# Attention steps of a decoder layer: the same operations on four engines in another order

### What is the reference?

```python
def reference(x, fside_S2_0, ctx_2048, Wq, Wk, Wv, Wo, L0_xattn_k, w1, w2, w3):
    # x: 8 sequences of 128 rows, 256 wide; 16 heads of 16 over 4 key/value heads
    x = x + attn(layernorm(x), Wq, Wk, Wv, Wo)
    x = x + long_conv_gate(layernorm(x), L0_xattn_k, fside_S2_0, ctx_2048, ctx_2048, 8)
    x = x + bitlinear_ffn(layernorm(x), w1, w2, w3)
    return x

def attn(x, Wq, Wk, Wv, Wo):
    q, k, v = rope(heads(x @ Wq)), rope(heads(x @ Wk)), heads(x @ Wv)
    scores = einsum('bhqd,bhkd->bhqk', q, k) * scale + alibi
    weights = softmax(where(causal, -inf, scores))
    return merge(einsum('bhqk,bhkd->bhqd', weights, v)) @ Wo
```

### What was edited?

The calls within the loops over the steps are put in another order on TensorE, ScalarE, VectorE and GpSimd; `rope` now runs for the sequence three ahead in place of two. No operation is added or taken away, and no wait is changed within a function. At the end, the projection of sequence 5 stands ahead of the last maximum's transposition.

```diff
@@ block.tensor
             for s in range(1, B):
                 scores(s, 0)
                 t_m(s - 1, 1)
-                at_step(t_p, s - 2)
+                at_step(project, s - 3)
+                at_step(qkv, s + 5)
                 scores_t(s - 1, 1)
                 t_m(s, 0)
-                at_step(qkv, s + 5)
-                at_step(project, s - 3)
+                at_step(t_p, s - 2)
                 scores_t(s, 0)
+                scores(s, 1)
                 at_step(t_a, s - 2)
-                scores(s, 1)
                 values(s - 1)
                 if s < B - 1:
                     at_step(t_v, s - 3)
+            project(B - 3)
             t_m(B - 1, 1)
             t_p(B - 2)
             scores_t(B - 1, 1)
-            project(B - 3)
@@ block.scalar
             for s in range(1, B):
                 e_m(s - 1, 1)
+                if s > 1:
+                    at_step(hi_parts, s + 2)
+                at_step(e_qkv, s + 5)
                 e_m(s, 0)
                 exps(s - 1, 1)
-                at_step(e_qkv, s + 5)
-                at_step(hi_parts, s + 2)
+                if s == 1:
+                    hi_parts(3)
                 exps(s, 0)
+                at_step(mids, s + 2)
                 at_step(e_a, s - 2)
-                at_step(mids, s + 2)
                 e_pv(s - 1)
@@ block.vector
             for s in range(1, B):
+                if s > 1:
+                    at_step(lows, s + 1)
                 maxima(s, 0)
-                at_step(rope, s + 2)
                 if s == 1:
+                    rope(3)
                     stats1_of(6, 7)
                     moments1(4)
-                at_step(normalise, s - 2)
+                    rests(3)
                 at_step(residual2, s - 3)
                 at_step(moments2, s - 3)
-                at_step(rests, s + 2)
+                at_step(rope, s + 3)
+                at_step(normalise, s - 2)
+                if s > 1:
+                    at_step(rests, s + 2)
                 at_step(norm2, s - 3)
                 maxima(s, 1)
-                at_step(lows, s + 2)
@@ block.gpsimd
             for s in range(1, B):
+                at_step(v_copy, s + 3)
+                at_step(terms, s + 3)
+                at_step(rsqrt2, s - 3)
                 at_step(skip_sum, s - 4)
                 if s == B - 1:
                     products(0)
                     products(1)
-                at_step(rsqrt2, s - 3)
-                at_step(terms, s + 3)
-                at_step(v_copy, s + 3)
```

### Where does the old version spend its time?

The page is one execution under the profiler, slowest core; times in us unless marked ns, Lnnn a source line. Parts: engine busy times, 40 slices in busy tenths (PEclk is TensorE's granted clock), DMA queues, the critical chain, the costliest instruction groups (busy, mean ns, idle before and its releaser), DMA issues.

```text
span 208.3 us, 3675 instructions
## 1 busy us (share of the span) xinstructions
PE 187.6 (90%) x1249; PEld 120.5 (58%) x1249; DVE 170.4 (82%) x320; ACT 104.8 (50%) x205; POOL 98.3 (47%) x148
## 2 busy tenths in 40 slices
PE   7599998998888898799998999968999699979994
PEld 2255544554444554378877888853654375637683
DVE  0567975598998877489797999999999979999973
ACT  2368558667558444321059600306457557666651
POOL 5277305307172144358799998910175505371000
PEclk9999999999999999999999999999999789999999
DMA  6999660833706330011223332300000000000002
GB/s 187 350 408 397 212 127 2 129 66 60 131 0 126 69 60 3 2 50 50 76 79 95 93 93 76 101 0 0 0 3 2 2 25 28 0 25 0 28 26 74
DMA packets 25937, 16.95 MB, mean 81 GB/s; under 512 B 16448, under 2 KB 24768, under 8 KB 25920
## 3 DMA queue, kind: packets, MB, share of 16 engines
q1 hardware_dynamic: 25776, 16.19, 28.0%
q10 hardware_dynamic: 144, 0.53, 0.7%
HBM read 11.74 MB, written 1.05 MB: 61 GB/s over the span
## 4 chain that ended last, share of the span: by engine, by line
PE 35%; DVE 26%; issue 20%; POOL 12%; DMA 3%; ACT 3%; SPq 0%; POOLq 0%; DVEq 0%; ACTq 0%
PE ring L590 11%; DVE z L1122 4%; DVE oT L1125 4%; DVE nmax L1059 4%; PE pq_pproj L608 3%; POOL kv L1445 3%; POOL rot_b L1408 3%; DVE kv L1284 3%; DMA xs<-x 3%; PE pacc L632 3%; PE ring L457 3%; PE pacc L642 2%; PE ring L459 2%; PE ring L458 2%; PE pq_pproj L436 2%
## 5 line engine op out<-in xcount | busy, mean ns | idle before, releaser
L1445 POOL TENSOR_TENSOR kv<-vT,cT 128x512 f32<-128x512 f32 x32 | 33.7, 1077 | 0.8 <-PE ring L459 0.8
L1527 POOL TENSOR_TENSOR hv<-pT,hrc 128x1024 f32<-128x1024 f32 x6 | 11.4, 1903 | 31.2 <-DVE htop L1258 31.2
L457 PE MATMUL ring<-kv,toep 128*128 128x256 f32 x64 | 19.8, 391 | 2.7 <-DVE z L1122 1.8
L1059 DVE TENSOR_REDUCE nmax<-ring 128x8 f32<-128x1024 f32 x16 | 19.4, 1213 | 1.7 <-PE ring L369 1.7
L1122 DVE TENSOR_TENSOR z<-ring,cT 128x1024 f32<-128x1024 f32 (+1 forms) x17 | 19.6, 1151 | 1.0 <-PE ring L459 1.0
L1125 DVE TENSOR_REDUCE oT<-z 128x128 f32<-128x1024 f32 (+1 forms) x17 | 19.7, 1157 | 0.6
L458 PE MATMUL ring<-kv,toep 128*128 128x256 f32 x64 | 19.0, 379 | 0.0
L459 PE MATMUL ring<-kv,toep 128*128 128x256 f32 x64 | 19.0, 379 | 0.0
L1434 POOL TENSOR_TENSOR rs<-ve,half_neg 128x1 f32<-128x1 f32 x8 | 4.9, 618 | 29.9 <-DVE ve L1098 29.9
L788 ACT ACTIVATE pT<-ring 128x1024 f32<-128x1024 f32 x16 | 16.4, 1028 | 3.6 <-PE ring L391 3.6
L457 PEld LDWEIGHTS ring<-kv,toep 128*128 128x128 f32 x64 | 10.7, 189 | 6.8 <-issue 6.0
(11 more groups left out here) (186 smaller groups left out, 480.4 us busy)
## 6 DMA issues: line engine op xcount, KB each, us to landing
toep<-filt SPq DMA_DIRECT2D x32, 128.0 KB, 2.0
cT<-ctx_g SPq DMA_DIRECT2D x2, 512.0 KB, 7.8
w1f<-w1t SPq DMA_DIRECT2D x1, 1024.0 KB, 10.2
w2f<-w2t SPq DMA_DIRECT2D x1, 1024.0 KB, 12.3
w3f<-w3t SPq DMA_DIRECT2D x1, 1024.0 KB, 14.8
out<-res SPq DMA_DIRECT2D x8, 128.0 KB, 1.7
tab<-table ACTq DMA_DIRECT2D x1, 522.0 KB, 5.0
kv<-x_t SPq DMA_DIRECT2D x2, 256.0 KB, 5.7
```

The costliest lines, as they stand in the source:

```text
L457: mm(ring[:, slot, C:2 * C], toep[:, t % U, P:C], kvs[:, 0, :], start=True, stop=False)
L1059: V.tensor_reduce(nmax[:, u, heads], ring[:, 2 * r:2 * r + 2, :].rearrange("p g (i k) -> p (g i) k", i=GRP), AX.X, ALU.max, negate=True).t ...
L1445: Q.tensor_tensor(kv[:, t % NSLOT, :, :, :], vi, cj, ALU.mult).then_inc(sem("kv_ready"), 1)
```

### How long did it take before?

| | |
|---|---|
| time, median of 3 (lowest, highest) | 209.34 us (208.08, 209.79) |
| the profiled execution: time, span in the trace | 210.16 us, 208.3 us |
| busy of the span: PE / DVE / ACT / POOL | 187.6 / 170.4 / 104.8 / 98.3 us |
| granted TensorE clock, mean | 0.992 |
| busy in 49 to 57 us: PE / DVE / ACT / POOL | 6.77 / 7.60 / 4.58 / 3.62 of 8.00 us |
| busy in 97 to 154 us: PE / DVE / ACT / POOL | 53.24 / 53.73 / 20.65 / 39.90 of 57.00 us |

### What did the forecast say?

The prediction took VectorE to bound the full attention steps, busy 7.60 of 8.00 us from 49 to 57 us. Its terms, -2.7 - 1.0 - 1.0 + 1.7 = -3.0 us, gave 206.3 us, range 203.3 to 209.3.

### What happened to the run time?

The kernel now needs 1.3% less time.

The changed kernel takes 206.49 us, the median of 19 runs (205.13 to 208.98), against 209.31 us before in runs on the same chip (19 runs, 207.77 to 210.99): a ratio of 0.9874, with a 95% interval of 0.9846 to 0.9902. The ratio leaves out runs over 1.5% above the fastest of the same kernel, as three of the changed kernel are, so it is not the quotient of the two medians. The profiled execution took 207.29 us, with a span of 205.5 us in the trace.

A forecast was written before the change was run, and what follows sets the result against it.

The forecast's parts named there:

- Two waits, for the reciprocal root and for the projection, leave VectorE in the full steps: Steps after the first: root wait of 2.7 us in five steps and projection wait of 1.4 us go; 2.7 us counted.
- the gain could only come from idle time: Whole loop: no work is removed, so gain comes only from VectorE's idle time and the handovers at both ends.
- the way to a slower kernel: GpSimd's long operations hold VectorE 0.5 us more in six steps, step 1 delay 3.5 us: 211 us; slower by over 1%: 0.10.
- TensorE caps the last steps: Last steps: they come near TensorE's bound, so only 2.7 of 4.1 us of removed waits are counted.
- The early projection takes the residual's wait away: Steps after the first: the projection runs ahead of the first maximum, so the residual's wait of 1.4 us goes.
- A third wait, for the high parts of queries and keys, leaves step 2: Step 2: rests stops waiting 2.1 us for high parts made one step after their rope; 1.0 us counted, TensorE limits it.
- Step 1 loses 1.7 us to the moved copy of sequence 6: Step 1: the copy, waiting for a root until 32.19 us, now precedes maximum and exponential; second half some 1.7 us later.
- The projection of sequence 5 moves into TensorE's idle time ahead of the last transposed maximum: End of the loop: this projection of 1.13 us moves into 1.39 us of TensorE idle time, gaining 1.0 us.
- The work behind is unchanged and passes the gain on: Behind the loop: convolutions follow with the same work, so the 3.0 us gain should reach the end: 206.3 us.

### Why was the prediction right, though most of its terms were off?

The forecast was 206.3 us (203.3 to 209.3), faster by 3.0 us; the measured median is 206.49 us against 209.31 us, faster by 2.8 us. The main cause of the gain is that TensorE's new list and those of the other engines together take the waits out of steps 3 to 7, which shrank from 40.29 to 34.49 us. With TensorE's new list alone they took 41.84 us, with TensorE's old list under the other three new ones 41.78 us. With the moments put back right ahead of norm2, VectorE waited 3.3 us for the reciprocal root and 2.0 us for a transposition, and the steps took 36.56 us: 2.07 of the 5.80 us were gone. That kernel took 208.56 us, a ratio of 0.9991 (0.9957 to 1.0026) to the kernel before, though its lowest run, at full clock, was 207.14 us against 207.81. Most of what the steps won is spent again at both ends of the loop in the profiled run, 3.99 us of it in step 1.

- **Two waits, for the reciprocal root and for the projection, leave VectorE in the full steps: 2.7 of their 4.1 us.** The waits went, but the steps gained 5.80 us. VectorE's idle time fell by 2.05 us. The other part is busy time, 3.26 us beside one rope of 0.49 us that moved out. The prediction had held that the gain could only come from idle time. Small operations that had stood inside their own span for GpSimd stand less often: norm2 went from 942 to 731 ns in the mean, the cast and the subtraction behind a maximum from 268 and 321 to 172 and 168 ns. The prediction named these holds only as the way to a slower kernel and put the longest too low: one subtraction before had taken 0.99 us against 0.17, near six times its shortest time and not two to three. In these steps they went the other way. They did not vanish: VectorE is busy 170.4 us over the span in both kernels, and the held time now stands at the end of step 2 (one operation of 0.89 us instead of 0.22) and behind the last maximum (three operations, 2.6 us longer). What the holds are worth in steps 3 to 7 no run shows by itself.
- **TensorE caps the last steps.** Right: TensorE is busy 33.98 of 34.49 us in steps 3 to 7, and VectorE now waits for it, 1.8 us. Putting one transposition ahead of the scores again cost 1.28 us of these steps.
- **The early projection takes the residual's wait away.** Right in the trace, also with TensorE's new order alone, but it gains only with the other lists: with TensorE's alone the kernel took 208.62 us (208.05 us before), because normalise then waited 3.3 us for the later transposition. With TensorE's old order under the three other new lists VectorE waited 6.3 us for the projection, and the kernel took 218.57 us.
- **A third wait, for the high parts of queries and keys, leaves step 2, which gains 1.0 of its 2.1 us.** Wrong: step 2 took 7.98 us where it had taken 7.69. The wait for the high parts is gone from it, but VectorE now waits there for TensorE, whose work is unchanged: 0.97 us for a transposition at 42.80 us and 1.06 us for the second half's scores at 44.97 us. The last operation ahead of step 3 was held 0.67 us beside GpSimd's rope term as well. No run parts these.
- **Step 1 loses 1.7 us to the moved copy of sequence 6.** Right in kind, too small: 3.99 us. What it got wrong is that only the copy's delay was counted. That was sized well: with TensorE's old order under the three other new lists, at full clock, the second maximum came 1.41 us later behind the first than before the change; in the changed kernel it came 2.83 us later. The copy held TensorE idle for 2.28 us; then its granted clock fell from 1.00 to 0.50 (1.2 GHz) between 32 and 39 us, and the matmuls of that time took longer, two of the scores 1.03 us instead of 0.60. With the copy alone put back, step 1 took 9.09 us at a clock of 1.00, and the first convolution started 2.69 us earlier. So 2.97 us are the copy with its low clock; the other 1.02 us against the 8.07 us before come from the rest of the change.
- **The projection of sequence 5 moves into TensorE's idle time ahead of the last transposed maximum and gains 1.0 us.** Right by itself, wrong in the sum. With TensorE's new order alone, the stretch from the last maximum to the first convolution took 3.75 us, 0.89 us less than before. In the changed kernel it grew by 0.76 us. The projection is hidden, but skip sum and root had pushed two products of GpSimd behind that maximum, so four in a row held VectorE's cast and subtraction there 0.83 and 0.82 us too long. With the products moved away, these took 0.17 us each, the stretch 4.13 us (4.64 before the change), and the kernel 205.45 us.
- **The work behind is unchanged and passes the gain on.** Right for the work: 117.9 us from the first convolution to the end, in all five profiled kernels whose clock stayed at 1.00 there. The 119.53 us of the profile before hold a stretch at a clock of 0.57 (164 to 168 us); nine of thirteen later runs of that kernel had a mean clock of 0.999 or 1.000, with no room for one. The two profiles thus each hold one stretch at the low clock, in different places.

That the total came so near the forecast is luck. Up to the first convolution the two profiles differ by -5.80 + 3.99 + 0.29 + 0.76 - 0.45 = -1.2 us, where the forecast had 3.0 us, and the low clock behind it in the profile before makes up the other 1.6 us. For the orders without the clock, the lowest runs are the better measure: 207.77 us before and 205.13 us after, 2.6 us.

### What carries over to other kernels?

Where several engines run fixed lists, a reordering is one change of all lists: with the same new lists on the other three engines, TensorE's list made a difference of some 12 us (218.57 against 206.49 us), so price a move by what each other list has waiting at that point. Before moving an operation ahead of others, ask when its own last input arrives: one copy that waited 3.79 us held three engines. And a small operation of VectorE next to long ones of GpSimd had two prices here, 0.17 us or up to the 1.04 us of the long one; count where the long ones will land.

### What did the runs show of the hardware?

The Trainium skill, page "TensorE: Matmul & The Clock Gate", section "What's actually happening", says that TensorE's clock is halved or full by how busy the engine has been of late. The rows agree: 1.00 while the engine was busy 0.25 of 2.00 us (30 to 32 us), 0.50 from 34 to 38 us although it was then busy all the time. What had not been expected is that it fell here at all, behind a stretch in which TensorE stood idle 2.28 us (it did so in all four profiled kernels with this stretch, and not in one with 1.63 us and three with 0.36 us), that it does not fall in every run, and what it costs: of the 19 runs of the changed kernel three had a mean clock of 1.000 and took 205.13 to 205.30 us, seven had 0.991 or 0.992 and took 205.81 to 206.49 us, six had 0.983 and took 206.86 to 207.29 us, and three had 0.975 and took 208.75 to 208.98 us. Between 1.000 and 0.983 lie about 1.9 us of the same kernel's time, more than the 1.2 us between the lowest run with the copy put back and that of the changed kernel (203.97 and 205.13 us, both at 1.000). Nor was a median over a few runs free of it: the kernel before ran at 207.74 to 208.16 us in nine of thirteen runs of one call, at 0.999 or 1.000, and at 209.29 to 210.26 us in the four at 0.992.

The second is the price of a hold: with products of 1.04 us running back to back on GpSimd, both the cast and the subtraction of 8 columns took 1.00 and 0.99 us instead of 0.17, one product each, and the negated identity behind them 1.16 us instead of 0.22, while the maxima over 1,024 columns out of PSUM kept their 1.21 to 1.23 us throughout.
